# Combine products in strict turns of two engines, up tiles ahead, and unread products on TensorE

### What is the reference?

```python
def act_qdq(x):
    qmax = 2.0 ** (ACT_BITS - 1) - 1.0
    scale = jnp.maximum(jnp.max(jnp.abs(x)) / qmax, 1e-12)
    return jnp.clip(jnp.round(x / scale), -qmax - 1.0, qmax) * scale
...
x = act_qdq(x)
up = act_qdq(x @ lpbq_dequant(w_up).T)
gate = act_qdq(x @ lpbq_dequant(w_gate).T)
sig = fixed_qdq_u16(jax.nn.sigmoid(gate))
gate = act_qdq(gate * sig)
o = act_qdq(gate * up)
return o @ lpbq_dequant(w_down).T
```

### What was edited?

- Combine: the 24 products, in order, are split by parity. GpSimd takes the even ones and VectorE the odd ones; each waits until the other has finished the product before it.
- Roundings for the combine: ScalarE rounds ten tiles of up before the first gate tile, and after that two of up behind every three of gate.
- Gate chain: ScalarE takes each up tile out of PSUM one tile ahead of its former place (two tiles ahead from chunk 4 on), the first before the gate scale is known; the sigmoid table is loaded before. VectorE takes the maxima of up correspondingly earlier, and computes the up scale before the last two steps of the chain. Two scale operations become tensor_scalar.
- TensorE: `keep_busy` runs 128 x 128 by 512 products that nobody reads, 20 among and behind the last transposes, 10 after the x maximum was turned, and 20 around the turning of the o maximum.

```diff
+U_AHEAD = 10
...
+        def rest_products(k):
+            return (k * FP + 1) // 2
+        def first_products(k):
+            return k * FP // 2
+        def up_slot_of(c):
+            return c + 4 if isinstance(c, int) and c >= 4 else c + 8
...
-                    sp.wait_ge(o_first, c - 1)
-                    sp.wait_ge(o_rest, (FP - 1) * (c - 1))
+                    sp.wait_ge(o_first, first_products(c - 1))
+                    sp.wait_ge(o_rest, rest_products(c - 1))
...
-            def combine_rest(k, gate_slot, up_slot, pairs=range(1, FP)):
-                for j in pairs:
-                    pool.wait_ge(gsq_ready, k * FP + (j + 1))
-                    apart(pool, k * FP + (j + 1))
-                    pool.wait_ge(uq_ready, k * FP + (j + 1))
-                    apart(pool, k * FP + (j + 1))
-                    pool.tensor_tensor(int_pair(up_slot, j), int_pair(gate_slot, j), int_pair(up_slot, j), ALU.mult).then_inc(o_rest, 1)
-            combine_rest(0, 4, O_SLOTS[0])
-            with pool.Fori(1, 4) as k:
-                combine_rest(k, k + 4, k + 8)
-            for k in range(4, CHUNKS - 1):
-                combine_rest(k, k - 4, O_SLOTS[k])
-            combine_rest(CHUNKS - 1, CHUNKS - 5, O_SLOTS[CHUNKS - 1], range(1, FP - 1))
+            def even_product(t):
+                k, j = t // FP, t % FP
+                pool.wait_ge(gsq_ready, t + 1)
+                pool.wait_ge(uq_ready, t + 1)
+                if t >= 2:
+                    pool.wait_ge(o_first, t // 2)
+                o = int_pair(O_SLOTS[k], j)
+                pool.tensor_tensor(o, int_pair((k + 4) % CHUNKS, j), o, ALU.mult).then_inc(o_rest, 1)
+            for t in range(0, CHUNKS * FP, 2):
+                even_product(t)
...
-            def gate_chain(c, between):
+            def gate_chain(c, ahead):
                 for j in range(FP):
                     act.activation(int_pair(c, j), slot_pair(c, j), ACT.Copy, scale=col(INV_G)).then_inc(gq_ready, 1)
-                    between(j)
+                    first = isinstance(c, int) and c == 0 and j == 0
+                    if not first:
+                        ahead(c, j)
                     act.wait_ge(gq_ready, c * FP + (j + 1))
                     apart(act, c * FP + (j + 1))
                     if due((c - 1) * FP + (j + 1)):
                         act.wait_ge(gs_ready, (c - 1) * FP + (j + 1))
                         apart(act, (c - 1) * FP + (j + 1))
                     act.activation(sig[j], int_pair(c, j), ACT.Sigmoid, scale=col(SG)).then_inc(sig_ready, 1)
+                    if first:
+                        ahead(c, j)
+            def next_up(c, j):
+                if j < FP - 1:
+                    evac_up(c, j + 1, up_slot_of(c))
+                else:
+                    evac_up(c + 1, 0, up_slot_of(c + 1))
+            def second_next_up(c, j):
+                if j == 0:
+                    evac_up(c, FP - 1, up_slot_of(c))
+                elif c < CHUNKS - 1:
+                    act.wait_ge(up_spilled[c + 1 - 4], 16)
+                    evac_up(c + 1, j - 1, up_slot_of(c + 1))
+            act.preload_act_table_set("sigmoid_and_others")
+            evac_up(0, 0, 8)
             act.wait_ge(inv_g, 1)
-            gate_chain(0, lambda j: evac_up(0, j, 8))
-            with act.Fori(1, 4) as c:
-                gate_chain(c, lambda j: evac_up(c, j, c + 8))
+            gate_chain(0, next_up)
+            with act.Fori(1, 3) as c:
+                gate_chain(c, next_up)
+            act.wait_ge(up_spilled[0], 16)
+            gate_chain(3, next_up)
+            evac_up(4, 1, up_slot_of(4))
             for c in range(4, CHUNKS):
-                act.wait_ge(up_spilled[c - 4], 16)
-                gate_chain(c, lambda j: evac_up(c, j, c + 4))
-            def quant(k, gate_slot, up_slot):
+                gate_chain(c, second_next_up)
+            def quant_gate(k, j):
+                g = int_pair((k + 4) % CHUNKS, j)
+                act.activation(g, g, ACT.Copy, scale=col(INV_GS)).then_inc(gsq_ready, 1)
+            def up_rounded(tiles):
+                for t in tiles:
+                    k, j = t // FP, t % FP
+                    if k >= 4 and j == 0:
+                        act.wait_ge(up_back[k - 4], 16)
+                    quant_up(O_SLOTS[k], j)
+            act.wait_ge(inv_u, 1)
+            up_rounded(range(U_AHEAD))
+            act.wait_ge(inv_gs, 1)
+            for k in range(CHUNKS):
                 for j in range(FP):
-                    g = int_pair(gate_slot, j)
-                    act.activation(g, g, ACT.Copy, scale=col(INV_GS)).then_inc(gsq_ready, 1)
-                    if up_slot is not None:
-                        quant_up(up_slot, j)
-            act.wait_ge(inv_u, 1)
-            for j in range(FP):
-                quant_up(O_SLOTS[0], j)
-            act.wait_ge(inv_gs, 1)
-            quant(0, 4, None)
-            with act.Fori(1, 4) as k:
-                quant(k, k + 4, k + 8)
-            for k in range(4, CHUNKS):
-                act.wait_ge(up_back[k - 4], 16)
-                quant(k, k - 4, O_SLOTS[k])
+                    quant_gate(k, j)
+                first = U_AHEAD + 2 * k
+                up_rounded(range(first, min(first + 2, CHUNKS * FP)))
...
+            def keep_busy(count, home, parts):
+                for _ in range(count):
+                    pe.matmul(bank[home][:, :], parts[:, 0, 0, 0:P], parts[:, 0, :, 0:2 * P] if parts is wg_parts else parts[:, 0, 0:2, :],
+                              start=True, stop=True)
...
+            pe.wait_ge(w_parts, 3)
+            for n, count in ((BATCH - 5, 0), (BATCH - 4, 0), (BATCH - 3, 8), (BATCH - 2, 6), (BATCH - 1, 3)):
+                keep_busy(count, 0, wg_parts)
                 xn_transposes(n, n % UNROLL)
+            keep_busy(3, 0, wg_parts)
...
             spread_column(1, red_x, 1, all_x)
+            keep_busy(10, 0, wg_parts)
             pe.wait_ge(w_parts, 9)
...
+            pe.wait_ge(omax_done, CHUNKS * FP - 3)
+            keep_busy(10, 6, wd_parts)
             spread_column(5, red_o, 1, all_o)
+            keep_busy(10, 6, wd_parts)
             pe.wait_ge(u_evac, CHUNKS * FP)
...
-            def gate_chain(c, up_slot, pairs=FP):
-                for j in range(pairs):
-                    max_up(c, j, up_slot)
-                    integer_sigmoid(c, j)
-                    if j > 0:
-                        max_gs(c, j - 1)
-                    elif not isinstance(c, int) or c > 0:
-                        max_gs(c - 1, FP - 1)
-            gate_chain(0, 8)
-            with dve.Fori(1, 4) as c:
-                gate_chain(c, c + 8)
+            def gate_step(c, j):
+                integer_sigmoid(c, j)
+                if j > 0:
+                    max_gs(c, j - 1)
+                elif not isinstance(c, int) or c > 0:
+                    max_gs(c - 1, FP - 1)
+            def chain_by_one(c):
+                for j in range(FP):
+                    if j < FP - 1:
+                        max_up(c, j + 1, up_slot_of(c))
+                    else:
+                        max_up(c + 1, 0, up_slot_of(c + 1))
+                    gate_step(c, j)
+            def chain_by_two(c):
+                for j in range(FP):
+                    if j == 0:
+                        max_up(c, FP - 1, c + 4)
+                    else:
+                        max_up(c + 1, j - 1, c + 5)
+                    gate_step(c, j)
+            max_up(0, 0, 8)
+            chain_by_one(0)
+            with dve.Fori(1, 3) as c:
+                chain_by_one(c)
+            chain_by_one(3)
+            max_up(4, 1, 8)
             with dve.Fori(4, CHUNKS - 1) as c:
-                gate_chain(c, c + 4)
-            gate_chain(CHUNKS - 1, CHUNKS + 3, FP - 1)
+                chain_by_two(c)
             max_up(CHUNKS - 1, FP - 1, CHUNKS + 3)
             dve.wait_ge(umax_done, CHUNKS * FP)
             dve.tensor_reduce(red[:, 4:5], umax[:, :], AX.X, ALU.max).then_inc(red_u, 1)
-            integer_sigmoid(CHUNKS - 1, FP - 1)
-            max_gs(CHUNKS - 1, FP - 2)
+            gate_step(CHUNKS - 1, 0)
             max_everywhere(4, all_u, 1, 4)
-            dve.tensor_tensor(col(SU), allmax[:, 4:5], col(CG), ALU.mult).then_inc(u_scale_step, 1)
+            dve.tensor_scalar(col(SU), allmax[:, 4:5], col(CG), 1.0 / QMAX16, ALU.mult, ALU.mult).then_inc(u_scale_step, 1)
             dve.wait_ge(u_scale_step, 1)
-            dve.tensor_scalar(col(SU), col(SU), 1.0 / QMAX16, TINY, ALU.mult, ALU.max).then_inc(u_scale_step, 1)
+            dve.tensor_scalar(col(SU), col(SU), TINY, None, ALU.max).then_inc(u_scale_step, 1)
             dve.wait_ge(u_scale_step, 2)
             dve.reciprocal(col(CU), col(SU)).then_inc(u_scale_step, 1)
             dve.wait_ge(u_scale_step, 3)
-            dve.tensor_tensor(col(INV_U), col(CU), col(CG), ALU.mult).then_inc(inv_u, 1)
```

(54 more changed lines are left out.)

### Where does the old version spend its time?

One profiled execution on the slowest core, in us unless ns is written; L12 is line 12 of the kernel. 1 busy time (PEld: TensorE's weight loads), 2 busy tenths in 40 slices (PEclk: granted clock), 3 DMA queues, 4 the chain that ended last, 5 costly groups with the idle time before them and its releaser, 6 DMA issues.

```text
span 464.8 us, 7071 instructions
## 1 busy us (share of the span) xinstructions
PE 319.5 (69%) x2236; PEld 209.3 (45%) x2236; DVE 347.9 (75%) x661; ACT 308.6 (66%) x445; POOL 216.1 (46%) x223
## 2 busy tenths in 40 slices
PE   2977973767777723899999999996000000899996
PEld 1765652556666622344444433332000000788885
DVE  5999666479999875456565599999969888674742
ACT  1776657779999735264643999999399994543410
POOL 5778640389999860000000477777748872000000
PEclk9999987899999975799999999999555555799999
DMA  8870042456666111000000044301407002052422
GB/s 316 331 296 0 2 126 107 135 163 217 197 193 184 46 46 45 1 0 0 0 0 0 1 203 203 136 1 62 208 0 271 0 0 83 7 177 98 166 105 90
DMA packets 13320, 49.01 MB, mean 105 GB/s; under 512 B 1584, under 2 KB 3312, under 8 KB 11760
## 3 DMA queue, kind: packets, MB, share of 16 engines
q1 hardware_dynamic: 13296, 48.73, 29.3%
HBM read 33.98 MB, written 14.75 MB: 105 GB/s over the span
## 4 chain that ended last, share of the span: by engine, by line
PE 35%; DVE 30%; ACT 17%; issue 12%; POOL 2%; DMA 1%; DVEq 1%; SPq 0%; ACTq 0%
PE psum L1041 16%; PE psum L1074 14%; ACT arena L805 5%; ACT arena L831 4%; DVE umax L1391 4%; DVE gsmax L1416 3%; DVE arena L1262 2%; PE psum L983 2%; DVE wg_area L1421 2%; DVE arena L1274 2%; DVE bn_raw L1288 2%; ACT arena L810 2%; ACT wg_area L817 1%; DVE xmax L1310 1%; DVE arena L1136 1%
## 5 line engine op out<-in xcount | busy, mean ns | idle before, releaser
L615 POOL TENSOR_TENSOR arena<-arena,wg_area 128x1024 int32 x24 | 56.7, 2364 | 102.4 <-DVE wg_area L1421 102.4
L1041 PE MATMUL psum<-arena,wu_parts 128*128 (+1 forms) x288 | 65.9, 380 | 4.3 <-ACT arena L802 3.5
L1074 PE MATMUL psum<-wd_parts,arena 128*128 128x256 f16 x576 | 64.6, 276 | 4.4 <-DVE arena L1534 4.4
L1041 PE MATMUL psum<-arena,wg_area 128*128 (+1 forms) x288 | 64.3, 387 | 3.3 <-DVE arena L1376 3.3
L1074 PEld LDWEIGHTS psum<-wd_parts,arena 128*128 128x128 f16 x576 | 57.1, 99 | 12.0 <-issue 4.7
L868 PE MATMUL psum<-ident,red 128*128 128x128 f32 x6 | 2.5, 410 | 70.5 <-DVE red L1354 54.0
L1384 DVE TENSOR_REDUCE gmax<-arena (+1 forms) x24 | 29.3, 1220 | 27.7 <-ACT arena L789 27.7
L789 ACT ACTIVATE arena<-psum 128x1024 f32 (+1 forms) x24 | 24.6, 1024 | 33.4 <-PE psum L1041 33.4
L983 PE MATMUL psum<-arena 128*64 128x256 f32 (+1 forms) x256 | 26.9, 356 | 28.1 <-DVE arena L1262 28.1
L1041 PEld LDWEIGHTS psum<-arena,wu_parts 128*128 128x128 f16 x288 | 26.9, 97 | 42.7 <-ACT arena L802 9.2
L1041 PEld LDWEIGHTS psum<-arena,wg_area 128*128 128x128 f16 x288 | 28.6, 99 | 38.9 <-issue 6.3
(11 more groups left out here) (155 smaller groups left out, 755.1 us busy)
## 6 DMA issues: line engine op xcount, KB each, us to landing
arena<-running_max SPq DMA_DIRECT2D x16, 512.0 KB, 4.2
up_spill<-arena SPq DMA_DIRECT2D x4, 1536.0 KB, 5.0
arena<-up_spill SPq DMA_DIRECT2D x4, 1536.0 KB, 6.6
arena<-x SPq DMA_DIRECT2D x8, 512.0 KB, 6.0
arena<-ctx_t SPq DMA_DIRECT2D x4, 1024.0 KB, 7.8
arena<-ctx_nat SPq DMA_DIRECT2D x16, 256.0 KB, 4.2
x_spill<-arena SPq DMA_DIRECT2D x8, 512.0 KB, 5.2
arena<-x_spill SPq DMA_DIRECT2D x8, 512.0 KB, 4.1
```

The source lines that it names most:

```text
L615: pool.tensor_tensor(int_pair(c, j), int_pair(c, j), sigq[j], ALU.mult).then_inc(gs_ready, 1)
L1041: last = pe.matmul(bank[ft][:, :], parts[:, wp, k, ft * P:(ft + 1) * P], chunk_xq(c, xp, k), start=(n == 0 and k == 0), stop=(n == 2 and k ...
L1074: last = pe.matmul(bank[t][:, 0:HID], o_parts[v][:, o:o + P], wd_parts[:, wp, k, :], start=(q == 0 and k == 0), stop=(q == 2 and k == FT - 1))
```

### What were the times without the change?

| What | Value |
|---|---|
| Profiled execution, its own time | 466.51 us |
| Its span in the trace | 464.8 us |
| Busy: TensorE, VectorE, ScalarE, GpSimd | 319.5, 347.9, 308.6, 216.1 us |
| Chain that ended last: TensorE, VectorE, ScalarE, no visible wait | 35%, 30%, 17%, 12% |
| Gate projection starts | 187.41 us |
| First rounding of a gate tile in the gate chain | 255.92 us |
| First rounding of up, first rounding for the combine's gate | 337.46, 340.59 us |
| First and last product of the combine start | 341.92, 387.57 us |
| Last maximum of the combine ends | 391.36 us |
| Down product starts | 396.60 us |

### Faster or slower?

Faster: a run takes 1.0% less time than it did.

The changed kernel takes 462.3 us (median of five executions, 461.63 to 464.85 us) against 467.7 us before (median of five executions too, not of three; 466.2 to 468.62 us): a ratio of 0.9896, 95% interval 0.9861 to 0.993. The profiled execution of the changed kernel was the slowest of its five, 464.85 us with a span of 463.1 us, so its trace shows less than the median gain.

What follows compares the result with a forecast made beforehand. The prediction held that all three changed places lie on the chain that sets the end. From 467.7 us it took 3.6 us for half-speed starts and 1.5 us for the combine: 462.6 us, range 459.0 to 466.0 us.

Steps and rivals of the forecast that it cites:

- TensorE's half-speed starts: Gate projection and down product start at half clock; unread products in the idle time before them save 3.6 us together.
- The start of the projection: Gate projection: some 4.1 us run at half speed, costing 2.1 us, which unread products holding the full clock would save.
- the slow side of the prediction: Combine turns of 4.4 us cost 8 us more, half-speed products delay transposes: 471 us; chance of over 0.5% slower 0.04.
- The start of the down product: Down product: about 3.1 us run at half speed, losing 1.5 us, which unread products in the idle time would save.
- The scales: Before the combine: ScalarE starts rounding up some 6 us earlier, but ten roundings put the first product 0.7 us later.
- The combine: GpSimd and VectorE alternate products: 3.5 us plus 0.25 us hand-over per two tiles, twelve make 45 us; gain 1.5 us.

### Why the time came out as predicted, and its terms did not

The main cause of the gain of 5.4 us is TensorE's clock. With the unread products alone the kernel before takes 463.08 us; with everything else of the change and no unread product it takes 467.6 us, as before.

**The total.** The prediction said 462.6 us from two terms: 3.6 us for TensorE's half-speed starts, 1.5 us for the combine. The total was right (462.3 us), but by luck: two errors of opposite sign cancelled. The clock gave about 5.3 us by medians (467.6 us without any unread product, 462.3 us with them; 4.8 us when each is set against the kernel before of its own measurement, ratios of 0.9999 and 0.9896). The new order gave 0.2 us in the traces where 1.5 us was counted. Timed, it is not told from nothing: a ratio of 0.9999 (0.9981 to 1.0017) without the unread products, and with them 0.9896 against 0.9909, with intervals that overlap. By stages the unread products come to some 4.3 us (2.0 us in the projection, 0.5 us in the transposes, 1.6 us in the down stage, 0.2 us in the turn between combine and down product) and the order to 0.2 us; the rest of the 5.4 us is not located.

**The start of the projection** was put at 2.1 us: TensorE came to it at half speed and would now come at full speed. In the two profiled executions of before and after it is 2.0 us (66.69 to 64.66 us), so the mechanism and this size were right. Left out were the transposes and the turning of the x maximum, which also ran at half speed: 0.5 us. And the half-speed stretch is not the same in each kernel: without the unread products the changed kernel started its projection with 5.2 us of it, where the trace of before had 4.1 us. Together these products are worth 3.3 us by medians (467.6 to 464.26 us). The products did push a transpose back, as the slow side of the prediction feared: eight of them took 3.62 us at half speed, and the transposes behind them started at 178.27 us rather than at 176.51 us, where they stand without them. It cost nothing, because the later transposes then ran at full speed.

**The start of the down product** was put at 1.5 us. TensorE is idle through the whole combine (52.35 us in the trace of before), so it started at half speed. Where a trace kept the clock, the down stage took 66.7 us (with 18 products instead of 10, and with the short maxima of up), and where it lost it 68.2 to 68.5 us: 1.6 us, the predicted size. By medians the products add 2.0 us to those of the projection, but only 0.4 us without them. Ten products behind the o maximum were not enough to hold the clock each time: four traces have them, with the same idle time of 2.29 us behind them, and three of the four lost the clock. That most of the timed executions of the changed kernel kept it is argued and not seen. The argument is an estimate: its profiled execution, the slowest of five at 464.85 us, less the 1.6 us of the down stage and the 1.1 us of the early clock drop gives 462.15 us, and the four others took 461.63 to 462.75 us.

**The scales.** The prediction had ScalarE start its roundings of up about 6 us earlier, and do ten of them, so that the first product of the combine starts 0.7 us later. Counted from the gate maximum, ScalarE started 6.7 us earlier (76.68 us behind it against 83.36 us), and the first product came 88.30 us behind it against 87.82 us: 0.5 us later. ScalarE ended the tenth rounding of up some 0.4 us after the gate scale was there, as the prediction had reasoned. What the step did not say is why the gate chain itself cannot end earlier. It is paced by GpSimd's product (2.36 us) and VectorE's integer sigmoid in front of the next one (0.81 us of waiting), which take turns: 3.17 us a tile. VectorE's row looks as full, with two maxima and a sigmoid in every 3.17 us, but its sigmoid takes 1.00 us there and 0.68 us where it meets no product, so 0.3 us of each tile is VectorE standing. With the maxima of up cut to 16 columns the products still started 3.16 us apart. Taking up tiles ahead therefore moved VectorE's work out of a place where it had filled a wait. At the end of the chain VectorE waited 1.52 us for GpSimd's last product instead. And where it took two maxima of up in a row, its own work did become the bound for one tile: that step took 3.98 us, 0.8 us more than the others, and with the short maxima it is gone. The prediction did not count that loss; without it the order would have been worth some 1.0 us, by an estimate, and not 0.2 us. The Trainium skill, SBUF — State Buffer, section "Who interferes with whom", says that VectorE in a two-port mode, or with two SBUF inputs while GpSimd reads SBUF, and GpSimd exclude each other for a whole instruction. The traces agree: an integer sigmoid that met a product took 2.11 us, and the scale step went from 1.25 us as a tensor_tensor to 0.21 us as a tensor_scalar under a running product.

**The combine** is the step that failed: "A turn of two tiles is 3.5 us and some 0.25 us of hand-over; twelve make 45 us". A turn measured 3.89 us, twelve 46.7 us. VectorE's product took 1.22 us and not 1.15 us, and the two hand-overs 0.31 us together. From the first product to the start of the last it takes eleven turns and the wait for GpSimd in the twelfth, 45.3 us (340.99 to 386.25 us). The old order was bound by ScalarE, which had 44 roundings of 1.04 us left when the first product started, and needed 45.7 us (341.92 to 387.57 us), where the prediction reckoned 47 us beside its sum. So each turn is faster than ScalarE's old pace of 4.16 us for two tiles, but the three tiles of up that were already rounded ahead had given the old order most of that back. With the maxima behind it the combine went from 49.46 to 48.78 us; the start is 0.5 us later, and 0.2 us is left. With turns of 3.75 us, as predicted, it would have been 1.5 us more, by an estimate from eleven turns.

**Still open:** why 18 products behind the o maximum did not lower the median (463.04 us against 462.3 us) although its trace kept the clock. Two of its four executions took 462.3 us and two 463.75 us or more, at lower mean clocks (0.893 and 0.889 against 0.896), and its trace had a clock of 0.58 from 116 to 120 us, in code that the change does not touch. The clock in that early stage was only seen in the profiled executions and was not tried on its own. Open too is why the clock survives the 2.29 us before the down product in one execution and not in the next.

### What carries over to other kernels?

Here TensorE, idle or used in short bursts before a long run of matmuls, started each of them at half speed (4.1 to 5.2 us of it at the projection, 3.1 us at the down product of the kernel before); unread products in that pause were cheap and gave more than a reordering of three engines. Two engines that exclude each other pace a loop by the sum of their alternate instructions (2.36 and 0.81 us here), whatever their busy shares say: look for an instruction whose duration changes with its neighbour before counting work. When a change is made of several parts, price them by stages between fixed events of the trace, because a correct total can hide two terms that err in opposite ways.

### What was not expected of the hardware?

The granted clock differs from execution to execution at the same place of the same code. After the same idle time of 2.29 us before the down product it fell in three traces (in that of the changed kernel 0.70 from 394 to 396 us, then 0.50) and stayed at 1.00 in the fourth. From 112 to 120 us, in the softmax stage, it was 1.00 in six of eight profiled executions and fell in two: to 0.71 from 116 to 120 us in the changed kernel, which made that stage 1.1 us longer, and to 0.58 with 18 products. From 80 to 90 us it was below 1.00 in all eight, at 0.59 to 0.81. In 22 timed executions of the kernel before the time goes largely with the mean clock: ten at 0.879 took 466.4 to 467.4 us, five at 0.872 took 468.2 to 469.0 us. A single trace is therefore good to about 1 to 2 us in this kernel for whatever depends on the clock.
